# Half 1's LayerNorm statistics made at the end of two stages, and the shared expert's gates spread once per half

**Trace summary.** The page is one execution under the profiler, slowest core; times in us unless marked ns, Lnnn a source line. Parts: engine busy times, 40 slices in busy tenths (PEclk is TensorE's granted clock), DMA queues, the critical chain, the costliest instruction groups (busy, mean ns, idle before and its releaser), DMA issues. The chain is left out here.

```text
span 1133.4 us, 23254 instructions
## 1 busy us (share of the span) xinstructions
PE 1016.6 (90%) x9292; PEld 832.1 (73%) x9292; DVE 708.4 (63%) x1737; ACT 482.0 (43%) x863; POOL 195.1 (17%) x167
## 2 busy tenths in 40 slices
PE   9979989979998899989799999795798899889997
PEld 5747777867777687878678887684696777678786
DVE  1567778877884565565556766557646667554644
ACT  1447777723343335434233333344342434334443
POOL 4100000020001233434330000032101001133341
PEclk9989999989996899999989999967798999889999
DMA  9500000000001122322000000010100000032332
GB/s 325 201 2 3 2 1 2 2 2 2 3 18 34 50 83 86 109 91 89 8 2 2 2 2 2 1 38 1 38 1 1 3 2 21 31 98 82 98 99 70
DMA packets 17707, 48.29 MB, mean 43 GB/s; under 512 B 3072, under 2 KB 5248, under 8 KB 17472
## 3 DMA queue, kind: packets, MB, share of 16 engines
q1 hardware_dynamic: 17600, 46.80, 12.7%
HBM read 45.61 MB, written 1.05 MB: 41 GB/s over the span
## 5 line engine op out<-in xcount | busy, mean ns | idle before, releaser
L1661 POOL TENSOR_TENSOR p_WML<-p_raw,p_WMH 128x768 fp32r<-128x768 f32 x56 | 103.8, 1854 | 161.6 <-ACT p_WMH L1775 156.1
L1811 ACT ACTIVATE p_AHI<-p_A 128x512 fp32r<-128x512 f32 x62 | 39.2, 632 | 167.7 <-DVE p_A L1898 167.6
L1898 DVE TENSOR_TENSOR p_A<-p_A,PS 128x512 f32<-128x512 f32 x62 | 42.6, 688 | 81.0 <-PE PS L1707 80.2
L1350 ACT ACTIVATE p_E<-PS 128x768 f32<-128x768 f32 x64 | 51.7, 807 | 90.7 <-PE PS L1207 90.7
L1454 DVE TENSOR_REDUCE p_mx<-PS 128x2 f32<-128x512 f32 x64 | 44.1, 689 | 54.5 <-PE PS L1171 54.4
L744 PE MATMUL PS<-p_FT,p_PTS 128*128 128x128 f32 x512 | 63.8, 278 | 12.1 <-DVE XNS L934 10.8
L744 PEld LDWEIGHTS PS<-p_FT,p_PTS 128*128 128x128 f32 x512 | 60.0, 192 | 17.3 <-DVE p_PTS L976 15.9
L1902 DVE TENSOR_TENSOR p_ALO<-p_A,p_AHI 128x512 fp32r<-128x512 f32 x62 | 44.8, 723 | 43.3 <-ACT p_AHI L1811 43.3
L83 PE MATMUL PS<-p_WMH,p_AHI 128*128 128x256 f32 x224 | 63.1, 282 | 3.5 <-DVE p_ALO L1902 3.3
L85 PE MATMUL PS<-p_WMH,p_ALO 128*128 128x256 f32 x224 | 62.6, 279 | 0.0
L84 PE MATMUL PS<-p_WML,p_AHI 128*128 128x256 f32 x224 | 62.5, 279 | 0.0
(11 more groups left out here) (523 smaller groups left out, 3302.3 us busy)
## 6 DMA issues: line engine op xcount, KB each, us to landing
p_raw<-in_moe SPq DMA_DIRECT2D x56, 448.0 KB, 3.3
p_fr<-in_fold SPq DMA_DIRECT2D x16, 480.0 KB, 4.4
p_raw<-in_wpack SPq DMA_DIRECT2D x8, 416.0 KB, 5.7
p_early_raw<-in_moe SPq DMA_DIRECT2D x6, 448.0 KB, 3.2
CP<-in_consts SPq DMA_DIRECT2D x1, 1725.0 KB, 9.8
XS<-in_x SPq DMA_DIRECT2D x1, 1024.0 KB, 14.6
W2R<-in_ffn SPq DMA_DIRECT2D x4, 256.0 KB, 3.5
p_W3R<-in_ffn SPq DMA_DIRECT2D x4, 256.0 KB, 3.3
```

Source lines behind the costliest of these rows:

```text
L1350: act.activation(E[:, n % 4], PS[:, ST:ST + 2, 0:384], ACT.Exp, scale=scale).then_inc(s["ex"], 1)
L1661: g.tensor_tensor(WML[:, n % RING, :], raw[:, i % RAW, 0:SEL], WMH[:, n % RING, 0:SEL].bitcast(F32), ALU.subtract).then_inc(s["w_lo"], 1)
L1898: v.tensor_tensor(A[:, b, :], A[:, b, :], PS[:, GS_BANK, :], ALU.mult).then_inc(s["ag"], 1)
```

**Old kernel.**

| | before |
|---|---|
| median of three runs | 1134.09 us |
| the profiled execution | 1135.15 us, span 1133.4 us |
| TensorE matmul busy | 1016.6 us, 90% of the span |
| VectorE busy | 708.4 us, 63% |
| ScalarE busy | 482.0 us, 43% |
| GpSimd busy | 195.1 us, 17% |
| mean granted TensorE clock | 0.943 of full speed |
| gate_columns matmuls (line 1707) | 62, of 0.39 us each, the next matmul begins 0.23 us after one of them began |
| stats_late: bn_stats of line 207 | 14, of 0.41 us each |

**Task.**

```python
x = x + g * graph_attention(...)          # layer 0 attention, two GAT layers with elu
x = x + g * transformer_block(ln(x))      # layer 0 ffn: RMS norm, rope attention of 16 heads,
                                          #   then 8 routed experts, top 2, width 176, and one
                                          #   shared expert, width 704, times a sigmoid gate
x = x + g * latent_attention(ln(x), ...)  # layer 1 attention
x = x + g * lora_experts(ln(x))           # layer 1 ffn
x = x + g * causal_attention(ln(x))       # layer 2 attention
x = x + g * capacity_experts(ln(x))       # layer 2 ffn
x = x + g * latent_kv_attention(ln(x))    # layer 3 attention
x = x + g * experts(ln(x))                # layer 3 ffn: 8 routed experts of width 176, top 2,
                                          #   and one shared expert of width 352, gate 1

def ln(x):                                # before every part
    return (x - mean(x)) / sqrt(var(x) + 1e-5)

def experts(h):                           # one gate per token and expert
    a = silu(h @ Wgate) * (h @ Wup)       # hidden units of all experts side by side
    return (a * gate_of_owner(unit)) @ Wdown
```

**Change tried.** It has two parts.

The statistics: at the end of the graph attention and of the layer 0 experts, bn_stats and bn_aggr of half 1 are run by VectorE, and the two GpSimd operations that make the reciprocal root of them, in that stage, ahead of its barrier. The next stages (the layer 0 attention and the latent attention) leave out stats_late and the two GpSimd operations of half 1. In the layer 0 attention the normalisation of half 1 (ln_vector) moves from step 1 of the loop to ahead of the loop. The layer 3 attention, the layer 3 experts and the other stages keep the late statistics.

The gates: in both expert stages the tiles from index 11 on (8 x 176 = 1408 = 11 x 128) belong wholly to the shared expert, whose owner is the same for all units. The spread gates are made for tiles 0 to 11 and left in the bank for the tiles behind: 5 of 17 are left out in layer 0 and 2 of 14 in layer 3, for each half.

```diff
--- before.py
+++ after.py
@@ -682,7 +682,8 @@
 
                     @block.gpsimd
                     def _(g):
-                        stats_rms_gpsimd(g, s, 0)
+                        for h in range(HALVES):
+                            stats_rms_gpsimd(g, s, h, h)
 
                     @block.tensor
                     def _(pe):
@@ -945,10 +946,9 @@
                             if l:
                                 v.wait_ge(s["y"], g + 1)
                                 v.scalar_tensor_tensor(XS[:, x, :], XNS[:, x, :], gate[:, 0:1], XS[:, x, :], ALU.mult, ALU.add).then_inc(s["y_x"], 1)
-                                if h == 0:
-                                    stats_vector(v, s, h, t, "y_x", x + 1)
-                                    if t == TT - 1:
-                                        stats_done(v, s, h)
+                                stats_vector(v, s, h, t, "y_x", x + 1)
+                                if t == TT - 1:
+                                    stats_done(v, s, h, TT * h)
 
                         low(0, "t")
                         low(0, "s")
@@ -1084,7 +1084,6 @@
                         for i in range(4):
                             g.tensor_scalar(MSEL[:, i, :], const("mselq")[:, i:i + 1].broadcast_to([P, P]), 1.0, None, ALU.mult).then_inc(s["sel"], 1)
                         if own:
-                            stats_rms_gpsimd(g, s, 1)
                             g.tensor_scalar(rstdl[:, :], mvs[:, :, 1], 1e-5, None, ALU.add).then_inc(s["l_eps"], 1)
                             g.wait_ge(s["l_eps"], 1)
                             for h in range(HALVES):
@@ -1550,7 +1549,10 @@
                             v.wait_ge(s["sel_z"], 2)
                             maxima(0)
                             highest(2)
-                        stats_late(v, s, 1)
+                        if own:
+                            ln_vector(v, s, 1)
+                        else:
+                            stats_late(v, s, 1)
                         for n in range(NP):
                             if not own and n:
                                 for c, i in due(n - 1):
@@ -1566,7 +1568,7 @@
                             if own:
                                 for c, i in due(n):
                                     evacuate(c, i)
-                            if n == 1:
+                            if n == 1 and not own:
                                 v.wait_ge(s["ln_rstd"], 1)
                                 ln_vector(v, s, 1)
                             if n % 4 == 1 and n >= 5:
@@ -1622,6 +1624,12 @@
                 AHI = ph.sb("AHI", [P, 3, TOK], F32R)
                 ALO = ph.sb("ALO", [P, 3, TOK], F32R)
                 lgp = PS[:, AUX, 0:64].rearrange("p (t e) -> p t e", t=TT)
+                SHARED = -(-NE * (MOE_I if layer == 0 else H3) // P)
+
+                def gates_made(n):
+
+                    h, i = divmod(n, tiles)
+                    return h * (SHARED + 1) + min(i, SHARED) + 1
 
                 def tile(n, lo, hi):
 
@@ -1662,6 +1670,8 @@
                                             ALU.subtract).then_inc(s["w_lo"], 1)
                             if layer != 3 and n == tiles + 4:
                                 stats_gpsimd(g, s, 0, 0)
+                        if layer != 3:
+                            stats_gpsimd(g, s, 1, 1)
 
                     @block.tensor
                     def _(pe):
@@ -1745,7 +1755,8 @@
                             if n < NV:
                                 hidden(n)
                             if n <= NV:
-                                gate_columns(n - 1)
+                                if (n - 1) % tiles <= SHARED:
+                                    gate_columns(n - 1)
                             down(n - LAG)
                             if n == 3:
                                 norm_in(0)
@@ -1894,7 +1905,7 @@
                             if n == tiles + 1:
                                 outputs(0)
                             v.wait_ge(s["au"], n + 1)
-                            v.wait_ge(s["gs"], n + 1)
+                            v.wait_ge(s["gs"], gates_made(n))
                             v.tensor_tensor(A[:, b, :], A[:, b, :], PS[:, GS_BANK, :], ALU.mult).then_inc(s["ag"], 1)
                             v.wait_ge(s["a_hi"], n + 1)
                             if n >= 3:
@@ -1936,6 +1947,7 @@
                                 v.wait_ge(s["nx_hi"], k + 1)
                                 v.tensor_tensor(HL[:, k, :], PS[:, AUX, :], HH[:, k, :].bitcast(F32), ALU.subtract).then_inc(s["nx_lo"], 1)
                         outputs(1)
+                        stats(1)
 
 
         def latent_attention():
@@ -1984,7 +1996,6 @@
                         g.wait_ge(s["mk_in"], 32)
                         for t in range(NT):
                             g.tensor_scalar(XNS[:, t, :], MU[:, t % 2, :], -1.0e38, None, ALU.mult).then_inc(s["mkf"], 1)
-                        stats_gpsimd(g, s, 1)
                         g.wait_ge(s["tr_done"], 1)
                         g.tensor_scalar(HN[:, :, :], MB[:, :, :], -1.0e38, None, ALU.mult).then_inc(s["mkg"], 1)
                         g.wait_ge(s["mkg"], 1)
@@ -1992,8 +2003,8 @@
                             g.wait_ge(s["mkf"], t + 1)
                             g.tensor_tensor(XNS[:, t, :], XNS[:, t, :], HN[:, t // 2, :], ALU.add).then_inc(s["mk"], 1)
                         for h in range(HALVES):
-                            stats_gpsimd(g, s, h, h + 1)
-                            bias_gpsimd(g, s, h, h, h + 1)
+                            stats_gpsimd(g, s, h, h)
+                            bias_gpsimd(g, s, h, h)
 
                     @block.tensor
                     def _(pe):
@@ -2240,7 +2251,7 @@
                                 g = 2 * j + qt
                                 stats_vector(v, s, j // 2, g % TT, "res", g + 1)
                             if j % 2:
-                                stats_done(v, s, j // 2, TT * (j // 2) + TT)
+                                stats_done(v, s, j // 2, TT * (j // 2))
 
                         for r in range(2):
                             v.wait_ge(s["kb_hi"], r + 1)
@@ -2254,9 +2265,7 @@
                             highest(n)
                             if n == 1:
                                 maxima(0)
-                                stats_late(v, s, 1)
                         maxima(1)
-                        v.wait_ge(s["ln_rstd"], 1)
                         ln_vector(v, s, 1)
                         for n in range(NP):
                             if n + SQ < NP:
```

**Outcome.** Change in run time: -0.66%.

Nine executions with the change have a median of 1125.28 us (1119.47 to 1134.96), nine of the kernel before 1133.83 us (1130.82 to 1139.76). The ratio is 0.9934, with a 95% interval of 0.9911 to 0.9958, which is 7.5 us less (4.8 to 10.1); the two medians alone lie 8.6 us apart. The same kernel measured a second time had a ratio of 0.9943 (0.9920 to 0.9965), 6.5 us less.

What follows compares the result with a forecast made beforehand. TensorE was taken to bound both expert stages, without gaps in their steady part. Gates 5.9, latent attention 1.4 + 0.7, layer 0 attention 0.3, minus barriers 1.8 and 1.0, gave 5.5 us less: 1128.6 us, range 1124.8 to 1132.3 us.

Steps and rivals of the forecast that it cites:

- The step that one matmul costs its spacing of 0.23 us, not its listed 0.39 us: Expert stages: fourteen spread-gate matmuls go, each costing 0.23 us spacing; eleven in the steady run give 2.5 us.
- The step that the stage ends give more than the matmuls that are gone: End of half 1, both expert stages: earlier chain removes waits of 0.59 and 1.06 us, 3.4 us together.
- The whole gates term: Both expert stages: 2.5 us from the steady run plus 3.4 us at the ends, 5.9 us less.
- The step on the latent attention's opening, 1.4 us of wait and 0.7 us of clock: Latent attention's start: 1.4 us of TensorE's 1.85 us row-maximum wait goes; 0.7 us for partly avoiding the lower clock.
- The step that the layer 0 attention gives 0.3 us: Layer 0 attention: the late statistics hide behind TensorE at the lower clock, so only 0.3 us is gained.
- The step on the two later barriers, 1.8 and 1.0 us: Statistics ahead of barriers cost 1.8 us at the graph attention's end, 1.0 us at the layer 0 experts' end.
- The strongest way to the slower side: Barriers idle TensorE almost 4 and 3 us, clock falls opening both stages, gates' tail gain fails: 1136 us.

**Why the prediction was right, and which terms were off.**

I had forecast 5.5 us less, 1128.6 us, with a range of 1124.8 to 1132.3 us. Measured were 1125.28 us, a ratio of 0.9934 (0.9911 to 0.9958), and 0.9943 (0.9920 to 0.9965) in a second measurement. The first time lies near the lower edge of the range. I had given a gain of over 0.5% a chance of 0.46, slightly below that of no change, and the gain was 0.66% and 0.57%. That the sum came so near is in part luck, since misses of opposite sign stand in it, as the steps below show.

**The main cause.** The gain comes from the gates. With the gates part alone the kernel had a ratio of 0.9956 (0.9942 to 0.9970), 5.0 us less; with the statistics part alone 1.0000 (0.9984 to 1.0016).

**The step that one matmul costs its spacing of 0.23 us, not its listed 0.39 us.** It held. With ten of the fourteen matmuls gone, those of the last two tiles of each expert stage kept, the kernel had a ratio of 0.9978 (0.9966 to 0.9990), 2.5 us less; ten spacings are 2.3 us.

**The step that the stage ends give more than the matmuls that are gone.** It held, but the sum was right by luck. In the layer 0 experts the last 39.4 us up to the last down became 2.35 us shorter, where the five matmuls gone from them would give 1.15 us, and the waits of TensorE for the low part of the activations fell from 0.59 and 1.06 us to one of 0.70 us, because VectorE no longer waits 1.72 us for the spread gates ahead of the gate product of the last tile but one. With the last two tiles' matmuls put back, the waits of 0.59 and 1.06 us returned, and the stretch was 1.7 us longer than with the gates alone. By the times the four last matmuls of the two stages are worth 5.0 - 2.5 = 2.5 us, with intervals that overlap. I had counted both waits as gone, 1.65 us in each stage; only 0.95 us of them goes, and 0.70 us stays. I had also counted eleven matmuls in the steady part and nothing for the spacings of the last ones; ten are there, and the last two of a stage add 0.46 us. With 0.3 us more that no row explains, 1.7 us came out in spite of it. The whole gates term, which I had put at 5.9 us, measured 5.0 us (3.4 to 6.6).

**The step on the latent attention's opening, 1.4 us of wait and 0.7 us of clock.** The mechanism was right and the size of the clock term too small. The wait for the row maximum fell from 1.85 to 0.50 us, 1.35 us less. The 9 us behind it ran at a granted clock of 1.00 instead of 0.62, and the same matmul further on began 5.68 instead of 8.39 us behind the end of the wait: the higher clock gave 2.7 us and not 0.7 us. I had put the time at the lower clock at 4.5 us; a mean of 0.62 over 8.99 us between full and half clock is (1 - 0.62) x 8.99 / 0.5 = 6.8 us. Against this stands a loss that I had left out of the sum: behind the longer barrier the granted clock of the stage's first 5 us was 0.66 instead of 1.00, and the first wait for a row maximum ended 6.55 instead of 5.26 us behind the stage's start, 1.3 us later. Together that is 1.35 + 2.7 - 1.3 = 2.8 us, and the stage became 181.40 - 178.62 = 2.8 us shorter. It took 178.6 or 178.7 us in all four profiles with its statistics early, and 181.4, 181.3, 181.2 and 180.1 us in those without.

**The step that the layer 0 attention gives 0.3 us.** It gave nothing that the trace shows. Between the same two waits of TensorE behind the stage's opening lie 344.03 - 253.70 = 90.33 us before and 347.56 - 257.25 = 90.31 us after. The work had been hidden beside TensorE before, as the term assumed, and so there was nothing to win.

**The step on the two later barriers, 1.8 and 1.0 us.** They measured 3.59 - 1.96 = 1.6 us and 2.35 - 1.62 = 0.7 us of more waiting. The power on four numbers per partition took GpSimd 1.01 us, with nothing beside it. So costs and gains of the statistics nearly balance, 1.6 + 0.7 us of waits against 2.8 us in the latent attention, as the ratio of 1.0000 of the statistics alone says.

**The strongest way to the slower side, 1136 us by lower clocks behind the barriers.** After the longer barrier ahead of the latent attention the first 11 us did run at a granted clock of 0.84 instead of 1.00, and the 1.3 us named above were lost there, but the rest of the stage gained more. In the layer 0 attention the first 25 us ran at 0.73 instead of 0.80, but at 0.73 also with the gates alone, where the barrier is as short as before. The gates' gain at the stage ends came, and the time of 1136 us did not.

**What stays open.** The cost of the early statistics at the end of the graph attention is seen as 1.6 us of barrier in the trace, but the run with them alone had a ratio of 1.0001 (0.9982 to 1.0021), so that no net cost is shown in the time. The graph attention with its barrier took 173.4 to 175.3 us in four profiles with them and 171.2 to 172.6 us in four without. The statistics ahead of the latent attention alone had a ratio of 0.9981 (0.9960 to 1.0002), 2.2 us less, with no gain just inside the interval. The difference between the whole change (6.5 and 7.5 us less) and its gates alone (5.0 us less) is within the intervals too. And the LoRA experts, the stage behind the latent attention, were 2.3 us or more shorter in all four profiles with the early statistics, but also in one without; whether that is an effect of them is not shown.

**What to carry to other kernels.**

A matmul that is repeated with the same result is worth its spacing in the steady part of a loop, and more at the loop's end, where the elementwise chain behind it has no other matmul to hide under: look there for the wait of the engine that consumes it. Work that the next stage hides under matmuls should not be moved ahead of a barrier, where the slowest small operation is bare; it can pay only where the next stage shows a wait behind it, and more so if that wait also costs TensorE its clock. Here the one place with such a wait gave 2.2 us, with no gain just inside the interval. When two profiles differ by more than the medians, compare them stage by stage, take untouched stages as the measure of chance, and look within a touched stage for the first instruction that differs: what was gained ahead of it is not the change's.

**What the runs showed of the hardware that was not expected.**

Stages whose instructions the change does not touch differed between profiles by several us. The LoRA experts took 69.5 or 69.6 us in three profiles and 66.9 to 67.2 us in the five others, with nothing between; all four with the early statistics ahead of them are among the five. The layer 0 attention took 152.3 us in one and 146.2 to 149.6 us in seven. In a stretch of 27.1 us of that attention the granted clock was 0.62, 0.75 and 0.87 in three kernels whose matmuls there are the same, and 262, 296 and 305 rows of them fell into it. A wait of the same 1.77 us in the latent attention was followed by 9 us at a granted clock of 0.62 in one kernel and of 0.81 in another. So the clock's level at a given place of the program is not fixed by that place, and a difference of 5 us in one stage of one profile is no evidence for a change.
